# Attention on one Trainium2 core: two steps of the pass in the opposite order of array shapes, and the combined maximum ahead of a low part

## The chip, the cores and the metric

The kernel runs on one core of one Trainium2 chip, in one launch. The metric is the device time of that launch in microseconds (us), as the median of the runs shown. Five engines work side by side, each through its own instructions in order: TensorE (PE, with its weight loads shown apart as PEld), VectorE (DVE), ScalarE (ACT), GpSimd (POOL) and SyncE (SP, which here only issues DMAs). They wait for one another by semaphores that are written out by hand.

## What is computed

One block of a transformer: a layer norm with modulation, causal attention with 16 heads, and a layer norm followed by a mixture of 32 experts, of which each token takes four, with a shared expert. The change touches attention alone. Cut to that:

```python
# x: [4, 1024, 128]; 16 heads of 64
h = _layernorm(x) * (1 + ca) + sa
q, k, v = (einsum('BSE,EHK->BSHK', h, w) for w in (w_q, w_k, w_v))
logits = einsum('BSHK,BMHK->BSHM', q, k) / sqrt(64)        # query S, key M
probs = softmax(logits + causal_mask, axis=3)
out = einsum('BSHM,BMHK->BSHK', probs, v)
x = x + ga * einsum('BSHK,EHK->BSE', out, w_o)
```

## The kernel before

Attention takes the four sequences one after the other, and in each the heads in eight pairs, so that there are 32 passes (`it` 0 to 31), and one closing pass with only the rest of the last pair. A pass has twelve steps, one for each of the twelve units (512 queries by 128 keys) below the diagonal: units 0 to 3 belong to the first 512 queries, units 4 to 11 to the second. Units 0 to 3 and 8 to 11 hold a part of the diagonal and are narrower, the further down the narrower; units 4 to 7 are full.

Step i of pass `it` puts these works of different pairs side by side:

- `scores_t` (line 503): the transposed scores of unit i of this pair, four products for each of the two heads into one of the two buffers of `ps_st`. The two heads hold 64 rows of the array each, which the profile shows as 64\*128. ACT makes the exponentials of it (`exponentials`, line 862) and POOL masks the diagonal block (line 441).
- `scores` (line 526): the scores of the next pair for its maxima, one tile of queries, also 64\*128, into `ps_mx`, of which there is one. Where the tile holds the diagonal, two products of shape 128\*128 add a mask behind it (line 542). DVE takes the maximum (`maxima`, line 1104), and line 529 holds the next `scores` until that is done. `MAXIMA` (line 35) gives the order: tiles of 128 to 512 keys for the first four, then two entries for each of the other four tiles, the full 512 keys first and the part with the diagonal second. Entry m is at step m + 2; entries 10 and 11 fall into steps 0 and 1 of the next pass.
- one work with the full array (128\*128) or none: the projections of q and k for the next pair (steps 0, 1, 3, 4), `turn_max` (the maxima turned, steps 2 and 9), `spread_inverse` and `output` (steps 5 and 6 for the first 512 queries of the pair before, 7 and 8 for the second), and in odd passes the projections of v (steps 10 and 11). All of them go through the one buffer `ps_p`. `add_lanes` (sums of the weights, at steps 9 and 2) has shape 128\*64.
- `values` (line 554): the weights of unit i - 2 times v, two heads with 64 columns of the array each: 128\*64.

TensorE does `scores_t`, `scores`, the full-array work and `values` in this order in every step, and `turn_max` for the next pair behind `values` in step 9. DVE does `add_weights` (line 1160), `maxima`, then the rest of the step: `low_part` (the remainder of a projection that the rounded high part leaves, line 1093), `split_max` (line 1112: for the second 512 queries it takes the smaller of two entries, rounds it and keeps the remainder), `invert`, `scale_rows`, `add_up`. ACT does the exponentials first in each step, and then copies: `high_part`, `shift_out`, `sum_out`, `raw_out`, `v_out`. SP carries the sums to lanes and the inverses back (`invert`, line 376).

Of the kernel before, what the change touches and what calls it, by code (L numbers as in the profile page):

```python
# [13 lines left out]
P = 128  # L14
# [5 lines left out]
BANK = 512  # L20
TILES = S // P
ALL = B * TILES
PAIRS = HEADS // 2
HK = HEADS * KQ
CH = S // BANK
CT = BANK // P
# [6 lines left out]
UNITS = [(ch, kb) for ch in range(CH) for kb in range(CT * (ch + 1))]  # L33
STEPS = len(UNITS)
MAXIMA = [(t, 0, (t + 1) * P, True) for t in range(CT)] + [
    m for t in range(CT, TILES) for m in ((t, 0, BANK, False), (t, BANK, (t + 1) * P - BANK, True))]
PROJECTIONS = ((KEYS, 0), (QUERIES, 0), (QUERIES, 1), (KEYS, 1))
PROJECT_AT = (0, 1, 3, 4)
MAX_TERMS = 1
DIAGONALS = CH * CT  # L40
ADDS = STEPS - CH
RING = 4
M_AT, PV_AT = 2, 2

ROUTER_PASS, STATS_PASS, ROOT_PASS, LOGIT_PASSES, ROUTE_PASS = 2, 17, 18, (18, 20), 25
SCATTER_AT = (ROUTE_PASS + 2) * STEPS + 9
# [236 lines left out]
def attention(nc, sem, xs, mod, ident, mean, rstd, x_tok, c, wmod, w_q, w_k, w_v, w_o, sorted_h, zeros_in, h2,  # L283
# [6 lines left out]
    with ExitStack() as ctx:  # L290
# [82 lines left out]
        with nc.Block() as block:  # L373
# [98 lines left out]
            def _(pe):  # L472
                mm, tr = nc.tensor.matmul, nc.tensor.transpose

                def wait(on, value):

                    if not isinstance(value, int) or value > 0:
                        pe.wait_ge(on, value)
# [47 lines left out]
                def scores(it, par, m, banks=ps_mx):  # L526

                    t, c0, n, diagonal = MAXIMA[m]
                    wait(max_done, it * STEPS + m - (it == 0 and 0 < m < STEPS - M_AT))
                    if m in (0, CT, CT + 1):  # L530
                        wait(hi_done if MAX_TERMS == 1 else qk_ready, it * 4 + {0: 2, CT: 3, CT + 1: 4}[m])
                    width = max(n, 2 * P)
                    qs, ks = slice(t * P, (t + 1) * P), slice(c0, c0 + width)
                    terms = ((q_hi[:, par, qs], k_hi[:, par, ks]), (q_hi[:, par, qs], k_lo[:, par, ks]),
                             (q_lo[:, par, qs], k_hi[:, par, ks]))[:MAX_TERMS]
                    for k, (queries, keys) in enumerate(terms):
                        for hd, rows in enumerate(heads):
                            last = mm(banks[:, hd, 0:width], queries[rows], keys[rows], start=k == 0,  # L538
                                      stop=k == len(terms) - 1)
                    if diagonal:  # L540
                        for hd in range(2):
                            last = mm(banks[:, hd, n - P:n], ident_bf[:], mask_bf[:], start=False, stop=True,  # L542
                                      skip_group_check=True)
                    last.then_inc(m_full, 1)
# [139 lines left out]
                def one_pass(b, r, cur, nxt, prv, turn):  # L684
                    it = b * PAIRS + r
# [1 line left out]
                    closing = r == PAIRS  # L687
                    filling = nxt and par == 1
                    v_base = b * (2 * PAIRS) + (r + 1) * 2
                    for i in range(STEPS):  # L690
                        if cur:
                            scores_t(it, par, i)
                        m = i - M_AT
                        if m >= 0 and nxt:
                            scores(it + 1, 1 - par, m)
                        if m < 0 and cur:
                            scores(it, par, STEPS + m)


                        if i == 0 and nxt:  # L700
                            if par == 0:
# [87 lines left out]
                            turn_h(1, ps_p, h if b + 1 < B - 1 else spare)  # L789


                        v = i - PV_AT
                        if v >= 0 and cur:
                            values(it, p, v, b * (2 * PAIRS) + r // 2 * 4 + 4)
                        if v < 0 and prv:
                            values(it - 1, (r - 1) % PAIRS, STEPS + v)
                        if i == 2 and prv:
                            if cur:
                                wait(shift_done, it * CH + 2)
# [22 lines left out]
            def _(act):  # L822
# [21 lines left out]
                def ht_high(n, ch, src):  # L844
                    wait(ht_full, n + ch + 1)
                    nc.scalar.copy(ht_hi[:, ch * BANK:(ch + 1) * BANK], src).then_inc(ht_hi_done, 1)
# [95 lines left out]
                def one_pass(b, r, cur, nxt, prv, turn):  # L942
                    it = b * PAIRS + r
                    par = r % 2
                    filling = nxt and par == 1
                    v_base = b * (2 * PAIRS) + (r + 1) * 2
                    buf = (r + 1) // 2 % 2
                    for i in range(STEPS):
                        if cur:
                            exponentials(it, i)  # L950
                        if it == 0 and 3 <= i < 3 + TILES:
                            for b_sq in range(1, B):
                                squares(b_sq, [t for t in range(TILES) if 3 + ((b_sq - 1) * TILES + t) // 3 == i])
                        if it == 1 and i == 1:
                            act.wait_ge(var_done, 2)
                            nc.scalar.activation(var[:, TILES:ALL], var[:, TILES:ALL], ACT.Sqrt).then_inc(root_done, 1)
                        if it == 0 and i in (6, 8):
                            output_weights_out(i // 2 - 3)
                        if it == STATS_PASS and i >= CT:
                            squares2(i // TILES, range(i % CT * 2, i % CT * 2 + 2))  # L960
                        if it == ROOT_PASS and i == 1:
                            act.wait_ge(var_done, 3)
                            nc.scalar.activation(var[:, 0:PT], var[:, 0:PT], ACT.Sqrt).then_inc(root_done, 1)
                        if it == ROUTE_PASS and i == 8:
                            part.exponentials(nc, act, weight)
                        if nxt and i in PROJECT_AT:
                            high_part(it + 1, 1 - par, PROJECT_AT.index(i))
                        if i == 2 and cur:
                            shift_out(it, 1)
                        if i == 9 and cur:  # L970
                            sum_out(it, 0)
                        if it == ROUTER_PASS and i == 10:
                            wait(wot_full, 3)
                            nc.scalar.copy(part.rwt[:], ps_p[:, 0:E]).then_inc(wot_copied, 1)
                        if it in LOGIT_PASSES and i >= 10:
                            turned_out(LOGIT_PASSES.index(it), i - 10)
                        if it == ROUTE_PASS + 1 and i == 11:
                            wait(part.place_full, 1)
                            nc.scalar.copy(part.place[:].rearrange("p t e -> p (t e)"), ps_p[:]).then_inc(placed_done, 1)
                        if i in (10, 11) and filling:  # L980
                            v_out(v_base, buf, (i - 10) * 2)
                        if i in (10, 11) and turn:
                            ht_high(b * CH + CH, i - 10, ps_p[:])
                        if i == 9 and nxt:
                            shift_out(it + 1, 0)
                        if i == PV_AT + CT - 1 and cur:
                            raw_out(it, par, 0)
                        if i == PV_AT - 1 and prv:
                            raw_out(it - 1, 1 - par, 1)
                        if i == 2 and prv:  # L990
                            sum_out(it - 1, 1)
                        if i in (10, 11) and filling:
                            v_out(v_base, buf, (i - 10) * 2 + 1)
# [5 lines left out]
            def _(dve):  # L999
# [272 lines left out]
                def one_pass(b, r, cur, nxt, prv, turn):  # L1272
                    it = b * PAIRS + r
                    par = r % 2
                    closing = r == PAIRS
                    for i in range(STEPS):
                        if it == 0 and i < B - 1:
                            means(i + 1)
# [24 lines left out]
                            logits_out(LOGIT_PASSES.index(it), 0)  # L1303
                        if it - 1 in LOGIT_PASSES and i == 0:
                            logits_out(LOGIT_PASSES.index(it - 1), 1)
                        if i > 0 and cur:
                            add_weights(it, par, i - 1)
                        if i == 0 and prv:
                            add_weights(it - 1, 1 - par, STEPS - 1)
                        m = i - M_AT  # L1310
                        if m >= 0 and nxt:
                            maxima(it + 1, m)
                        if m < 0 and cur:
                            maxima(it, STEPS + m)
                        if nxt and i in PROJECT_AT:
                            low_part(it + 1, 1 - par, PROJECT_AT.index(i))
                        if i == M_AT - 1 and cur:
                            split_max(it, 1)
                        if i == 4 and prv:
                            invert(it - 1, 1)  # L1320
                        if i == 5 and prv:
# [6 lines left out]
                            scale_rows(it - 1, 1 - par, 1)  # L1328
                        if i == 8 and prv:
                            add_up(it - 1, (r - 1) % PAIRS, 1)  # L1330
                        if i == 10 and closing:
                            finish(b, 1)
                        if i == 11 and cur:
# [634 lines left out]
```

## Time and profile before

| | |
|---|---|
| median of 3 runs | 1599.62 us (1597.04 to 1602.89) |
| the profiled execution | 1602.42 us, its span 1600.7 us |
| mean granted clock of TensorE | 0.968 |
| busy: PE, DVE, ACT, POOL | 92%, 74%, 43%, 24% of the span |

Attention reaches from about 80 us to 1200 us of the span; behind it lie the routing and the experts. In a timeline each row has the start in us, the duration in us, the engine, the line, the operation with its output and inputs, the shape of the array for TensorE, and how many instructions were merged into the row. A matmul's recorded duration overlaps that of the next, since they are pipelined; what one costs is the distance from its start to the start of the next. A bracket at the end is the idle time in front of a row and what ended it.

### The profile page before, as it was taken

To read this page: it belongs to the slowest core of one execution; us is meant where nothing else is said; L and a number is where in the kernel's file an instruction comes from. 1 tells how busy PE (TensorE), PEld (TensorE's weight loads), DVE (VectorE), ACT (ScalarE), POOL (GpSimd) and SP (SyncE) were. 2 spreads that over 40 slices of the span, in tenths; PEclk is the share of its full clock that TensorE was granted. 3 is DMA by queue.
4 is the path that set the end of the run, shared out by engine and by line. 5 is a ranking of instruction groups with operands and counts; after the bars stand their busy time and mean duration, and the time that the engine had idled before them with its cause. 6 is when DMAs were issued, how large, how long until landed. Compare 5 with 4: busy or idle time off the path is not lost. (4 is left out here: it accounts for less than half of the span.)

```text
span 1600.7 us, 27390 instructions
## 1 busy us (share of the span) xinstructions
PE 1475.2 (92%) x9278; PEld 856.4 (54%) x9281; DVE 1180.4 (74%) x2223; ACT 694.2 (43%) x1207; POOL 376.6 (24%) x543
## 2 busy tenths in 40 slices
PE   5999999999999999999999999999997649999995
PEld 3454555454555545455555454545543428778783
DVE  7867677878677787877777879796774655555788
ACT  4654444444444444464444444444442524334221
POOL 1101000001001010000000101017840027557573
PEclk9999999999999999999999999999998659999998
DMA  9100000000000000000000000001100526557312
GB/s 355 77 2 2 2 2 2 2 2 2 2 1 2 1 2 2 2 2 2 2 2 2 1 2 2 2 5 41 43 24 1 148 67 198 172 168 192 104 53 81
DMA packets 111834, 70.79 MB, mean 44 GB/s; under 512 B 32672, under 2 KB 103904, under 8 KB 111712
## 3 DMA queue, kind: packets, MB, share of 16 engines
q1 hardware_dynamic: 103376, 51.98, 11.2%
q0 software_dynamic: 8192, 16.79, 3.7%
q8 instruction: 76, 1.25, 0.3%
q10 hardware_dynamic: 144, 0.39, 0.1%
q14 instruction: 46, 0.38, 0.1%
HBM read 32.70 MB, written 35.65 MB: 43 GB/s over the span
## 5 line engine op out<-in xcount | busy, mean ns | idle before, releaser
L1109 DVE TENSOR_REDUCE part_max<-ps_mx 128x2 f32<-128x256 f32 (+1 forms) x379 | 363.3, 959 | 179.1 <-PE ps_mx L542 111.9
L870 ACT ACTIVATE probs_t<-ps_st 128x1024 f32<-128x1024 f32 (+3 forms) x384 | 311.5, 811 | 409.4 <-PE ps_st L522 365.6
L441 POOL TENSOR_SCALAR_AFFINE_SELECT probs_t<-probs_t 128x256 f32<-128x256 f32 x256 | 113.1, 442 | 1012.0 <-ACT probs_t L870 1011.7
L567 PE MATMUL ps_o<-probs_t,v_two 128*64 128x512 f32 (+3 forms) x1536 | 331.2, 510 | 0.1
L1179 DVE TENSOR_TENSOR sums<-sums,probs_t 128x1024 f32<-128x1024 f32 (+3 forms) x256 | 218.7, 854 | 31.7 <-POOL probs_t L441 26.1
L522 PE MATMUL ps_st<-q_hi,k_hi 64*128 64x512 f32 (+2 forms) x768 | 174.3, 450 | 1.4 <-DVE part_max L1109 1.4
L522 PEld LDWEIGHTS ps_st<-q_hi,k_hi 64*128 64x128 f32 x768 | 71.7, 183 | 190.3 <-issue 154.7
L567 PEld LDWEIGHTS ps_o<-probs_t,v_two 128*64 128x64 f32 x1536 | 78.9, 135 | 142.4 <-issue 105.8
L538 PE MATMUL ps_mx<-k_hi,q_hi 64*128 64x256 f32 (+1 forms) x758 | 136.8, 357 | 12.9 <-DVE part_max L1109 9.3
L1644 POOL DMA_INDIRECT fetched<-sorted_y,slot x128 | 122.2, 955 | 69.5 <-issue 38.4
L522 PE MATMUL ps_st<-shift,ones_r 64*128 64x512 f32 (+2 forms) x768 | 134.1, 345 | 0.0
L522 PE MATMUL ps_st<-q_lo,k_hi 64*128 64x512 f32 (+2 forms) x768 | 134.0, 345 | 0.0
L522 PE MATMUL ps_st<-q_hi,k_lo 64*128 64x512 f32 (+2 forms) x768 | 133.8, 345 | 0.0
L1718 PE MATMUL ps_b<-gate_up,x_t 128*128 x384 | 101.5, 387 | 0.4 <-ACT x_t L1778 0.2
L538 PEld LDWEIGHTS ps_mx<-k_hi,q_hi 64*128 64x128 f32 x758 | 72.0, 185 | 35.0 <-DVE part_max L1109 24.0
L1912 DVE COPY hid_t<-ps_d 128x256 f32<-128x256 f32 x96 | 40.7, 424 | 67.2 <-PE ps_d L1726 64.7
L1634 POOL DMA_INDIRECT sorted_h<-h_second,slot x64 | 61.3, 958 | 87.8 <-POOLq L1383 68.6
L587 PE MATMUL ps_p<-ot,wot 128*128 128x512 f32 x128 | 73.9, 660 | 4.6 <-DVE ot L1147 3.3
L522 PEld LDWEIGHTS ps_st<-shift,ones_r 64*128 64x128 f32 x768 | 72.8, 185 | 8.6
L522 PEld LDWEIGHTS ps_st<-q_hi,k_lo 64*128 64x128 f32 x768 | 72.6, 185 | 8.5
L428 POOL DMA_INDIRECT sorted_h<-h_first,slot x64 | 73.2, 1144 | 16.7 <-issue 16.2
L1179 DVE TENSOR_TENSOR sums<-probs_t 128x768 f32<-128x768 f32 x64 | 74.1, 1158 | 0.0
(313 smaller groups left out, 2405.3 us busy)
## 6 DMA issues: line engine op xcount, KB each, us to landing
sorted_h<-h_first SPq DMA_DIRECT2D x24, 512.0 KB, 6.1
rows<-sorted_h SPq DMA_DIRECT2D x48, 256.0 KB
sorted_y<-y_rows SPq DMA_DIRECT2D x48, 256.0 KB, 2.4
xs<-in_L_attn_x_BSE SPq DMA_DIRECT2D x4, 512.0 KB, 9.7
inv_row<-inv_parts SPq DMA_DIRECT2D x128, 4.0 KB
raw<-in_L_ffn_gate_w SPq DMA_DIRECT2D x8, 256.0 KB, 3.1
raw<-in_L_ffn_up_w SPq DMA_DIRECT2D x8, 256.0 KB, 3.4
raw<-in_L_ffn_down_w SPq DMA_DIRECT2D x8, 256.0 KB, 4.0
```

The source lines that it names most:

```text
L428: nc.gpsimd.indirect_dma_start(sorted_h[0], bass.IndirectOffsetOnAxis(ap=slot[:, t, j:j + 1], axis=0), h2[:, t, :], None).then_inc(scatter ...
L441: nc.gpsimd.affine_select(out=d, in_=d, compare_op=ALU.is_ge, fill=0.0, base=0, pattern=[[0, 2], [1, P]], channel_multiplier=-1).then_inc( ...
L522: last = mm(ps_st[:, u % 2, hd, off:BANK], keys[rows], queries[rows], start=n == 0, stop=n == len(terms) - 1)
L538: last = mm(banks[:, hd, 0:width], queries[rows], keys[rows], start=k == 0, stop=k == len(terms) - 1)
L567: last = mm(ps_o[cols, off:BANK], v_two[:, p // 2 % 2, kb, p % 2, cols], probs_t[:, u % RING, hd, off:BANK], start=(kb == 0), stop=(kb == ...
L587: mm(ps_p[:], wot[:, p, :], ot[:, ch, :], start=True, stop=True).then_inc(op_full, 1)
L870: nc.scalar.activation(probs_t[:, u % RING, :, off:BANK], ps_st[:, u % 2, :, off:BANK], ACT.Exp).then_inc(exp_done, 1)
L1109: nc.vector.tensor_reduce(part_max[:, :, m], banks[:, :, 0:n], AX.X, ALU.max, negate=True).then_inc(max_done, 1)
L1179: nc.vector.tensor_tensor(total[:, :, off:BANK], before[:, :, off:BANK], slot[:, :, off:BANK], ALU.add).then_inc(added, 1)
L1634: nc.gpsimd.indirect_dma_start(sorted_h[1], bass.IndirectOffsetOnAxis(ap=slot[:, PT + t, j:j + 1], axis=0), h[1][:, t, :], None).then_inc( ...
L1644: nc.gpsimd.indirect_dma_start(fetched[:, t, j, :], None, sorted_y[g], bass.IndirectOffsetOnAxis(ap=slot[:, g * PT + t, j:j + 1], axis=0)) ...
L1718: last = mm(ps_b[:, k % 2, r * 2 * H:(r + 1) * 2 * H], x_t[:, k % 2, r, :], gate_up[:, expert(four, k, r), :].rearrange("p a c -> p (a c)" ...
```

## The change

Steps 7 and 9 of every pass take TensorE's works in the opposite order: `values` first, then the full-array work (or `add_lanes`), then `scores`, then `scores_t`. In the other ten steps the order stays. The other engines follow: ACT's exponentials of steps 7 and 9 go behind the copies of these steps (in step 9 behind `sum_out`, and still ahead of `shift_out`); DVE's `maxima` of steps 7 and 9 go behind `scale_rows`, and `add_weights` of steps 7, 8, 9 and 10 go to the end of their step's list or near it. `MAXIMA` gives the part with the diagonal first and the full 512 keys second, so that the entries of steps 7 and 9 have no mask; with this, entry 4 waits for the last high part. In step 1 `split_max` for the second 512 queries goes in front of `low_part`.

```diff
-    m for t in range(CT, TILES) for m in ((t, 0, BANK, False), (t, BANK, (t + 1) * P - BANK, True))]
+    m for t in range(CT, TILES) for m in ((t, BANK, (t + 1) * P - BANK, True), (t, 0, BANK, False))]
...
+REVERSED = (7, 9)
...
-                    if m in (0, CT, CT + 1):
-                        wait(hi_done if MAX_TERMS == 1 else qk_ready, it * 4 + {0: 2, CT: 3, CT + 1: 4}[m])
+                    if m in (0, CT):
+                        wait(hi_done if MAX_TERMS == 1 else qk_ready, it * 4 + {0: 2, CT: 4}[m])
...
+                    for i in range(STEPS):
+                        if i in REVERSED:
+                            times_v(i)
+                        else:
+                            turned(i)
+                            for_maxima(i)
...
+                        if i in REVERSED:
+                            for_maxima(i)
+                            turned(i)
+                        else:
+                            times_v(i)
...
-                        if cur:
+                        if cur and i not in REVERSED:
                             exponentials(it, i)
...
+                        if cur and i in REVERSED:
+                            exponentials(it, i)
                         if i == 9 and nxt:
                             shift_out(it + 1, 0)
...
+                        if i not in REVERSED and i - 1 not in REVERSED:
+                            add_up_weights(i)
+                        if i not in REVERSED:
+                            reduce_maxima(i)
+                        if i == M_AT - 1 and cur:
+                            split_max(it, 1)
                         if nxt and i in PROJECT_AT:
                             low_part(it + 1, 1 - par, PROJECT_AT.index(i))
-                        if i == M_AT - 1 and cur:
-                            split_max(it, 1)
...
+                        if i in REVERSED:
+                            reduce_maxima(i)
+                        if i in REVERSED or i - 1 in REVERSED:
+                            add_up_weights(i)
```

Here `turned` calls `scores_t`, `for_maxima` calls `scores`, `times_v` calls `values`, `reduce_maxima` calls `maxima` and `add_up_weights` calls `add_weights`, each with the arguments that stood in the loop before.

## Rows read from the trace of the kernel before

**Rows 1.** Stretch of attention: busy us (count) by engine, clock, DMA share, GB/s

```profile
400.00:600.00 200.00, 195.52 (x1283) 102.68 (x1283) 149.79 (x236) 92.87 (x137) 19.79 (x46) 1.00 0.02 2
```

**Rows 2.** Waits from 80 to 1200 us: waiter, releaser, total us, times, longest

```profile
PE ps_p L550 <- DVE turned_max L1128: 19.8, 31, 1.0
...
PE ps_mx L538 <- DVE part_max L1109: 7.0, 21, 0.6
...
PEld ps_p L482 <- ACT shift L850: 3.8, 15, 0.3
```

**Rows 3.** Timeline of PE, steps 6 to 9 of one pass

```profile
531.96 0.39 PE L538 MATMUL ps_mx<-k_hi,q_hi 64*128 64x512 f32 x2
532.28 1.12 PE L587 MATMUL ps_p<-ot,wot 128*128 128x512 f32 x2
533.34 1.08 PE L567 MATMUL ps_o<-probs_t,v_two 128*64 128x512 f32 x4
534.35 0.50 PE L522 MATMUL ps_st<-q_hi,k_hi 64*128 64x512 f32 x2
534.68 0.39 PE L522 MATMUL ps_st<-q_lo,k_hi 64*128 64x512 f32 x2
534.91 0.40 PE L522 MATMUL ps_st<-q_hi,k_lo 64*128 64x512 f32 x2
...
535.59 0.28 PE L542 MATMUL ps_mx<-mask_bf,ident_bf 128*128 128x128 bf16 x2
535.68 0.48 PE L582 MATMUL ps_p<-inv_row,spread 128*128 128x512 f32 x1
...
541.55 0.29 PE L542 MATMUL ps_mx<-mask_bf,ident_bf 128*128 128x128 bf16 x2
541.76 1.08 PE L576 MATMUL ps_p<-sums,ones_c 128*64 128x512 f32 x4
542.67 1.03 PE L567 MATMUL ps_o<-probs_t,v_two 128*64 128x512 f32 x4
543.63 0.66 PE L550 MATMUL ps_p<-ident,turned_max 128*128 128x128 f32 x4
```

**Rows 4.** Timeline of PEld in step 9 of that pass

```profile
542.25 0.14 PEld L567 LDWEIGHTS ps_o<-probs_t,v_two 128*64 128x64 f32 x2 [0.28 <-issue]
```

**Rows 5.** Timeline of PE, steps 1 and 2 of the next pass

```profile
555.11 0.40 PE L538 MATMUL ps_mx<-k_hi,q_hi 64*128 64x512 f32 x2
...
558.47 0.63 PE L550 MATMUL ps_p<-ident,turned_max 128*128 128x128 f32 x4 [0.61 <-DVE turned_max L1128]
```

**Rows 6.** Timeline of DVE, the same steps

```profile
555.76 1.23 DVE L1109 TENSOR_REDUCE part_max<-ps_mx 128x2 f32<-128x1024 f32 x1 [0.62 <-PE ps_mx L542]
557.14 0.69 DVE L1100 SCALAR_TENSOR_TENSOR q_lo<-ps_p,q_hi 128x512 fp32r<-128x512 f32 x1 [0.16 <-ACT q_hi L836]
...
558.15 0.17 DVE L1128 TENSOR_TENSOR turned_max<-least,turned_max 128x8 fp32r<-128x8 f32 x1
```

**Rows 7.** Timeline of ACT, steps 9 and 10, then step 1

```profile
541.54 0.81 ACT L870 ACTIVATE probs_t<-ps_st 128x768 f32<-128x768 f32 x1 [2.17 <-DVE sums L1179]
...
544.33 0.58 ACT L850 CAST shift<-ps_p 128x512 fp32r<-128x512 f32 x1 [0.85 <-PE ps_p L550]
...
556.51 0.60 ACT L836 ACTIVATE q_hi<-ps_p 128x512 fp32r<-128x512 f32 x1 [0.39 <-PE ps_p L484]
```

**Rows 8.** Timeline of DVE, steps 7 and 8

```profile
536.73 0.68 DVE L1147 TENSOR_TENSOR ot<-ps_p,ot_raw 128x512 f32<-128x512 f32 x1
...
538.58 1.23 DVE L1109 TENSOR_REDUCE part_max<-ps_mx 128x2 f32<-128x1024 f32 x1
```

**Rows 9.** Timeline of SP's DMA queue in step 5

```profile
530.04 1.05 SPq L384 DMA_DIRECT2D inv_row<-inv_parts  x2
```

**Rows 10.** Timeline of PE, step 6 of a pass with extra work on DVE

```profile
569.97 0.50 PE L538 MATMUL ps_mx<-k_hi,q_hi 64*128 64x512 f32 x2 [0.22 <-DVE part_max L1109]
570.57 1.12 PE L587 MATMUL ps_p<-ot,wot 128*128 128x512 f32 x2
```

More of the change, by code:

```diff
@@ L689, in one_pass, with turned, for_maxima, times_v @@
                     v_base = b * (2 * PAIRS) + (r + 1) * 2
-                    for i in range(STEPS):
+                    def turned(i):
                         if cur:
                             scores_t(it, par, i)
[L693 to L697, printed above, removed]
+                    def for_maxima(i):
+                        if i >= M_AT and nxt:
+                            scores(it + 1, 1 - par, i - M_AT)
+                        if i < M_AT and cur:
+                            scores(it, par, STEPS + i - M_AT)
+                    def times_v(i):
+                        if i >= PV_AT and cur:
+                            values(it, p, i - PV_AT, b * (2 * PAIRS) + r // 2 * 4 + 4)
+                        if i < PV_AT and prv:
+                            values(it - 1, (r - 1) % PAIRS, STEPS + i - PV_AT)
+                    for i in range(STEPS):
[4 more added lines that the diff above has]
+                            for_maxima(i)
                         if i == 0 and nxt:
@@ L789, in one_pass @@
                             turn_h(1, ps_p, h if b + 1 < B - 1 else spare)
[L792 to L796, printed above, removed]
+                        if i in REVERSED:
[3 more added lines that the diff above has]
+                            times_v(i)
                         if i == 2 and prv:
@@ L1275, in one_pass, with reduce_maxima, add_up_weights @@
                     closing = r == PAIRS
+                    def reduce_maxima(i):
+                        if i >= M_AT and nxt:
+                            maxima(it + 1, i - M_AT)
+                        if i < M_AT and cur:
+                            maxima(it, STEPS + i - M_AT)
+                    def add_up_weights(i):
+                        if i > 0 and cur:
+                            add_weights(it, par, i - 1)
+                        if i == 0 and prv:
+                            add_weights(it - 1, 1 - par, STEPS - 1)
                     for i in range(STEPS):
@@ L1305, in one_pass @@
                             logits_out(LOGIT_PASSES.index(it - 1), 1)
[L1306 to L1314, printed above, removed]
+                        if i not in REVERSED and i - 1 not in REVERSED:
[4 more added lines that the diff above has]
+                            split_max(it, 1)
                         if nxt and i in PROJECT_AT:
                             low_part(it + 1, 1 - par, PROJECT_AT.index(i))
-                        if i == M_AT - 1 and cur:
-                            split_max(it, 1)
                         if i == 4 and prv:
```

## The prediction

> **What bounds the kernel now.** I read the waits first, then the timelines of one odd pass (it has the projections of v) engine by engine. In attention TensorE has no large idle time: of 200 us it is busy for 195.5, at a granted clock of 1.00, the upper of its two levels, 2.4 GHz, while DVE is busy for 149.8 and ACT for 92.9 [rows 1]. So time saved on another engine is worth something only where TensorE waits for it. Two such waits are there: `turn_max` (line 550) for DVE's `turned_max`, 19.8 us in 31 passes, and `scores` (line 538) for the maximum before it, 7.0 us [rows 2]. The rest must come out of what TensorE does while it counts as busy. The reader should therefore look at the distances between starts in its timeline, and see that the same matmul costs more at the border between two shapes of the array.
>
> **What a border costs.** Call 64\*128 R, 128\*64 C, 128\*128 F. The first pair of `scores_t` takes 0.33 us, the next 0.23: entering R costs 0.10. `scores` in front of `output` takes 0.32, so leaving R for F costs 0.09. `values` between F and R takes 1.01; `add_lanes`, of the same size, between F and C 0.91; `values` between C and F 0.96. So leaving C costs 0.10, entering it 0.05, and the bare work is 0.86. The mask pair takes 0.09 in front of another F and 0.21 in front of C: leaving F costs 0.12. `spread_inverse` behind a mask takes 0.41 (535.68 to `values` at 536.09, which is 0.86 plus both borders before the next block), of which 0.23 is the stream and 0.12 the exit, so entering F from F costs 0.06; from C no row shows it, and 0.10 is the bound from above, by the other entries. All of this is from [rows 3].
>
> **Part 1, the shapes.** From step 6 to the start of step 10 the order was R F C, R F C, R F C, R F C F, R (the F in front of the last C is the mask alone). It becomes R F C, C F R, R F C, C R F, R. Thirteen borders become nine. Gone are two C to R (2 x 0.20), two F to C (2 x 0.17) and one R to F (0.09); one F to R is new (0.22). That is 0.83 - 0.22 = 0.61 us a pass, less 0.04 for `spread_inverse`, which now follows C: 0.57. The widths in these steps stay the same in sum: two full entries of the maxima and two with the diagonal, before and after. Steps 10, 11, 0 and 1 swap a masked and an unmasked entry, and what one step gains the other loses; where a mask stands, an F follows it in most cases.
>
> The Trainium skill (TensorEngine Tiling (Array Packing), Key Properties) says that changing the tiling mode drains the array, and TensorE: Matmul & The Clock Gate (Step-by-step: what each phase is for) gives a drain of about 128 cycles, 53 ns at 2.4 GHz. By an estimate from these two pages four borders would be worth 0.21 us a pass and not 0.57, and the forecast below would be 1590. The rows show 0.15 to 0.22 us for a border, and I go by them.
>
> **Part 2, `split_max` ahead of `low_part`.** In step 1 DVE takes entry 11 from 555.76 to 556.99, waits 0.16 for ACT's `q_hi`, does the low part from 557.14 and then `split_max`, whose last instruction ends at 558.32; `turn_max` starts 0.15 later, at 558.47 [rows 5, 6]. `turn_max` needs both (the low part frees `ps_p`), so the order between the two saves only the wait on ACT. But entry 11 now has no mask: its product ends at 555.51 [rows 5], and the maximum can start 0.05 later, at 555.56 instead of 555.76. It ends at 556.79; `split_max` takes 0.57 behind it with 0.05 for the semaphore (557.83, the end of the low part, to 558.32 is 0.49, and it overlaps by 0.08), to 557.41. ACT's `q_hi` is there at 557.11 [rows 7], so the low part doesn't wait and ends at about 558.02. `turn_max` starts at 558.17: 0.30 earlier. The bounds are 0.20 (the earlier start alone) and 0.36 (the whole wait on ACT besides), since the three works of 1.23, 0.57 and 0.69 still stand in a row on DVE.
>
> **Part 3, what is given back.** (a) In step 9 `shift_out` now stands behind the exponentials of unit 9, which start when `scores_t` ends, about 0.12 us into `turn_max`, and take 0.81 [rows 7]. So it starts about 1.01 after the start of `turn_max` instead of 0.70 (543.63 to 544.33) [rows 3, 7], 0.31 later. Queued behind it is only ACT's next exponential; who waits for it are the projections of v in the odd passes, whose weight loads already waited for `shift_out` in 15 passes [rows 2]. They have little slack, so this costs 0.1 to 0.3 in half the passes. (b) Entry 9 is now 1024 elements wide in the maximum (1.23 us [rows 8]) instead of 768, and in even passes only `values` and one `scores_t` (about 0.80 and 1.04) lie between it and the next `scores`. Counting DVE's queue (two `add_weights` ahead of it), the maximum comes between 0.1 early and 0.2 late. (c) In step 7 `scale_rows` and then the maximum of entry 5 hang on `spread_inverse`: 0.48 + 0.05 + 0.60 (0.68 less an overlap of 0.08) + 1.23 + 0.05 = 2.41 us from its start [rows 3, 8]. TensorE needs until the next `scores` 0.45 + 0.33 + 8 pairs of 0.23 = 2.62. It fits by 0.2; cost nothing, or up to 0.1 where the weight load comes late. (d) `spread_inverse` is wanted about 0.4 us earlier in the pass (535.25 in place of 535.68). Its rows come by SP's DMA, issued until 531.09 [rows 9]; its landing is not in the rows, so the cost lies between 0 and 0.4. I take 0, since the issue ends over 4 us ahead. SP's and POOL's queues keep their order; `add_lanes` comes 0.7 us earlier, so `sum_out` and SP's first DMA do too. POOL's masking of unit 9 comes about 1.7 us later in step 9, and nothing needs it before step 11, except in the three passes at the end in which POOL also scatters; there `add_weights` may wait, 2 us in all at most. (e) Moving `values` ahead costs nothing: the exponentials of its unit are two steps old. For (a) to (c) I take 0.2 us a pass, between 0 and 0.6.
>
> **The sum.** 0.57 + 0.30 - 0.20 = 0.67 us a pass, in 31 passes (the count of the wait, [rows 2]) 20.8 us. The profiled execution, 1602.42 us (its span 1600.7 and 1.7 around it), would become 1581.6. The median is 2.8 us below that execution, so the forecast against it is 1599.62 - 20.8 = 1579 us, with 1570 to 1587 as this case's own range (nothing given back: 27 us; 0.25 a pass more: 13 us).
>
> **The rivals.**
> Weights aren't loaded ahead: at the two new C to C borders (units 4 to 5 and 6 to 7) the next `values` would pay exit and entry as before, 2 x 0.15, so the gain is 0.36 a pass, 11 us: 1588. Against it stands one row: at 542.25 weights of `values` are loaded while `add_lanes` still runs, at a border from C to C [rows 4]. For it: both units use the same 128 rows. The Trainium skill (TensorE: Matmul & The Clock Gate, What overlaps and what doesn't) has weight loads overlap with running matmuls only where the row group differs, which would bring exactly this; the row speaks against it here.
>
> One stall eats it: the maximum of entry 5 comes late in every pass by (c) or (d), TensorE restarts, and the gain is gone. A stall of this kind costs 0.22 idle and 0.28 in a slower `scores` (0.60 instead of 0.32), 0.50 together [rows 10, 3]: 0.67 - 0.50 = 0.17 a pass, 5 us: 1594 to 1599.
>
> DVE becomes the bound, and the kernel slower: `ps_mx` is one buffer, and steps 6 to 10 hold nearly all of DVE's wide works. If both the `scores` of step 8 and that of step 0 stall, and the projections of v or `output` behind them once more, each by 0.50, a pass loses 1.5 against 0.87 gained, 0.6 x 31 = 20 us: 1619. It decides from the point where DVE reaches `scale_rows` of step 7 over 0.9 us after `spread_inverse` ends. Against it: by the same working DVE stands idle for about a microsecond there, as `add_weights` was moved out of its way. For it: in passes with extra work on DVE such stalls are there today [rows 10].
>
> The change doing nothing for the shapes (borders cost the same in the new places) leaves Part 2 alone: 0.10 x 31 = 3 us, 1596, and goes with "same".
>
> **How the numbers follow.** About 0.3% (4.8 us) is what a measurement of this kernel can tell from no change. Forecast 0.60; weights or drain smaller 0.16; better than the forecast's range 0.02; one stall or no effect 0.13; slower 0.09. Faster is 0.60 + 0.16 + 0.02 = 0.78, same 0.13, slower 0.09. The range from 1569 to 1597 leaves out the slower case, the end of the stall's and the better one, under 0.2.
>
> **What would show it.** Right: `scores_t` of step 8 begins with 0.23 and not 0.33; `values` of unit 4 and 6 cost about 0.91, unit 7 about 0.86; `turn_max` of step 2 idles about 0.3 us less; steps 6 to 9 last about 12.7 us instead of 13.3. Wrong: `scores` of step 8 or step 0 waiting for `part_max` in ordinary passes; line 582 waiting for its row; weights of line 567 loaded only when the unit before has ended.

## The result, and the profile after

The changed kernel takes 1574.38 us (median of 4 runs, 1573.41 to 1574.83) against 1599.39 before (median of 4 runs, one more than in the table above, 1597.04 to 1602.89): a ratio of 0.984, with a 95% interval of 0.9827 to 0.9854. The forecast was 1579. Its profiled execution took 1574.09 us, with a span of 1572.3.

The first lines of the page after:

```profile
span 1572.3 us, 27360 instructions
PE 1451.0 (92%) x9280; PEld 862.1 (55%) x9281; DVE 1180.2 (75%) x2223; ACT 686.9 (44%) x1207; POOL 401.1 (26%) x543
```

TensorE was busy for 1475.2 us before and DVE for 1180.4. So the same work of TensorE takes 24 us less of busy time, as it would if what was saved stood at the borders of the shapes and was counted as busy. POOL was busy for 376.6 us before and now for 24 us more; the last section comes back to that.

A measure for all runs: each pass has two `turn_max`, in step 2 and step 9. The distance from the first to the second (steps 2 to 9) I call the first part of a pass, and that from step 9 to step 2 of the next pass the second part. The starts of TensorE's `turn_max` in the timeline after, around the odd pass that the forecast was worked on:

```profile
499.88 0.66 PE L552 MATMUL ps_p<-ident,turned_max 128*128 128x128 f32 x4
...
511.20 0.66 PE L552 MATMUL ps_p<-ident,turned_max 128*128 128x128 f32 x4 [0.26 <-DVE q_lo L1121]
...
533.37 0.66 PE L552 MATMUL ps_p<-ident,turned_max 128*128 128x128 f32 x4
...
547.88 0.66 PE L552 MATMUL ps_p<-ident,turned_max 128*128 128x128 f32 x4 [0.26 <-DVE q_lo L1121]
```

The second part behind an odd pass is 547.88 - 533.37 = 14.51 us; before it was 558.47 - 543.63 = 14.84 [rows 5, 3]. The first part is 533.37 - 511.20 = 22.17; before it was 22.79. Behind an even pass the second part is 511.20 - 499.88 = 11.32, where it was 11.36. I count from step 9 of the first pass on (71.85 before, 70.37 after). Over the 30 passes behind the first one, the first parts are 24.1 us shorter in sum and the second parts 2.1. The second part of the first pass is 1.5 us longer (13.04 before, 14.51 after): there `scores` waits for the maximum, as the timeline of TensorE after shows.

```profile
78.27 0.51 PE L540 MATMUL ps_mx<-k_hi,q_hi 64*128 64x512 f32 x2 [1.46 <-DVE part_max L1130]
```

So from step 9 of the first pass to the last `turn_max` it is 1103.0 us instead of 1127.6: this stretch of attention is 24.6 us shorter, and that is nearly the whole of the result.

**The shapes.** The timeline of TensorE after, steps 6 to 9 of that pass, which answers to [rows 3]:

```profile
522.34 0.28 PE L540 MATMUL ps_mx<-k_hi,q_hi 64*128 64x256 f32 x2
522.55 0.29 PE L544 MATMUL ps_mx<-mask_bf,ident_bf 128*128 128x128 bf16 x2
522.67 1.08 PE L589 MATMUL ps_p<-ot,wot 128*128 128x512 f32 x2
523.68 1.94 PE L569 MATMUL ps_o<-probs_t,v_two 128*64 128x512 f32 x8
525.55 0.50 PE L584 MATMUL ps_p<-inv_row,spread 128*128 128x512 f32 x1
525.98 0.50 PE L540 MATMUL ps_mx<-k_hi,q_hi 64*128 64x512 f32 x2
526.32 0.40 PE L524 MATMUL ps_st<-q_hi,k_hi 64*128 64x512 f32 x2
...
527.02 0.39 PE L524 MATMUL ps_st<-shift,ones_r 64*128 64x512 f32 x2
527.25 0.39 PE L524 MATMUL ps_st<-q_hi,k_hi 64*128 64x512 f32 x2
527.48 0.40 PE L524 MATMUL ps_st<-q_lo,k_hi 64*128 64x512 f32 x2
...
529.51 1.94 PE L569 MATMUL ps_o<-probs_t,v_two 128*64 128x512 f32 x8
531.27 1.03 PE L578 MATMUL ps_p<-sums,ones_c 128*64 128x512 f32 x4
532.24 0.50 PE L540 MATMUL ps_mx<-k_hi,q_hi 64*128 64x512 f32 x2
```

`values` of units 4 and 5 are one row of eight instructions, 523.68 to 525.55, 1.87 us where two apart cost 2 x 1.01; units 6 and 7 take 1.76 in front of `add_lanes`, which is 0.91 and 0.85 (the third pair of this block starts at 530.42). The weights of unit 5 are loaded ahead, while unit 4 runs; its first product starts at 524.59:

```profile
524.17 0.14 PEld L569 LDWEIGHTS ps_o<-probs_t,v_two 128*64 128x64 f32 x2 [0.28 <-issue]
```

`scores_t` of step 8 starts at 527.25 with 0.23 us to its second pair, not 0.33.

**The wait of `turn_max`.** The waits of TensorE after, from 60 to 1180 us, which answer to [rows 2]:

```profile
PE ps_mx L540 <- DVE part_max L1130: 12.9, 23, 1.5
PE ps_p L552 <- DVE q_lo L1121: 9.2, 28, 0.8
...
PE ps_p L584 <- DVE attn_t L1178: 1.4, 6, 0.4
```

`turn_max` waits 9.2 us (and 1.0 once for `turned_max`) instead of 19.8, and now for the low part, which is last. `scores` waits more for the maximum than before: 12.9, where the kernel before has 7.4 from 60 us on.

### The profile page after: what moved, and what is told of

It reads as the page before. It is cut to its first block and busy times, and to the rows that moved or that the text cites. A ratio compares the mean times of both kernels' runs of the same rounds, so it can differ in the third digit from the quotient of the medians.

```text
span 1572.3 us, 27360 instructions
## 1 busy us (share of the span) xinstructions
PE 1451.0 (92%) x9280; PEld 862.1 (55%) x9281; DVE 1180.2 (75%) x2223; ACT 686.9 (44%) x1207; POOL 401.1 (26%) x543
## 3 DMA queue, kind: packets, MB, share of 16 engines
q1 hardware_dynamic: 103376, 51.98, 11.4%
## 5 line engine op out<-in xcount | busy, mean ns | idle before, releaser
L1130 DVE TENSOR_REDUCE part_max<-ps_mx 128x2 f32<-128x1024 f32 (+1 forms) x379 | 361.1, 953 | 150.9 <-PE ps_mx L544 89.4
L889 ACT ACTIVATE probs_t<-ps_st 128x1024 f32<-128x1024 f32 (+3 forms) x384 | 307.9, 811 | 340.5 <-PE ps_st L524 336.6
L443 POOL TENSOR_SCALAR_AFFINE_SELECT probs_t<-probs_t 128x256 f32<-128x256 f32 x256 | 141.9, 555 | 961.6 <-ACT probs_t L889 958.5
L569 PE MATMUL ps_o<-probs_t,v_two 128*64 128x512 f32 (+3 forms) x1536 | 318.6, 507 | 0.1
L524 PE MATMUL ps_st<-q_hi,k_hi 64*128 64x512 f32 (+2 forms) x768 | 164.7, 425 | 1.5 <-DVE part_max L1130 1.5
L540 PE MATMUL ps_mx<-k_hi,q_hi 64*128 64x512 f32 (+1 forms) x758 | 142.8, 372 | 17.4 <-DVE part_max L1130 14.4
L874 ACT COPY sum_row<-ps_p 128x512 f32<-128x512 f32 x64 | 37.5, 587 | 136.2 <-PE ps_p L578 136.2
L524 PEld LDWEIGHTS ps_st<-q_lo,k_hi 64*128 64x128 f32 x768 | 73.1, 186 | 3.9
```

What stands on the lines that cost most here:

```text
L443: nc.gpsimd.affine_select(out=d, in_=d, compare_op=ALU.is_ge, fill=0.0, base=0, pattern=[[0, 2], [1, P]], channel_multiplier=-1).then_inc( ...
L524: last = mm(ps_st[:, u % 2, hd, off:BANK], keys[rows], queries[rows], start=n == 0, stop=n == len(terms) - 1)
L569: last = mm(ps_o[cols, off:BANK], v_two[:, p // 2 % 2, kb, p % 2, cols], probs_t[:, u % RING, hd, off:BANK], start=(kb == 0), stop=(kb == ...
L889: nc.scalar.activation(probs_t[:, u % RING, :, off:BANK], ps_st[:, u % 2, :, off:BANK], ACT.Exp).then_inc(exp_done, 1)
L1130: nc.vector.tensor_reduce(part_max[:, :, m], banks[:, :, 0:n], AX.X, ALU.max, negate=True).then_inc(max_done, 1)
```

## The experiments

Each kernel ran beside the kernel before on the same chip, and its ratio is against those runs: 1599.39 us for the changed kernel, 1599.81 for the next four rows, 1599.88 for the four after them, 1602.14 for the last. The last three columns are distances between starts of `turn_max`: medians over the passes without extra work on DVE (some fifteen, of which only four are even), and the whole from step 9 of the first pass to the last.

| kernel | time, us | ratio (95%) | first part | second part, odd / even | whole |
|---|---|---|---|---|---|
| before | 1599.39 | | 22.79 | 14.84 / 11.36 | 1127.6 |
| changed | 1574.38 | 0.9827 to 0.9854 | 22.16 | 14.51 / 11.32 | 1103.0 |
| split late | 1585.80 | 0.9888 to 0.9940 | 22.13 | 14.87 / 11.67 | 1113.8 |
| split only | 1594.41 | 0.9952 to 0.9981 | 22.82 | 14.63 / 11.14 | 1122.9 |
| masks swapped | 1599.68 | 0.9981 to 1.0008 | 22.81 | 14.64 / 11.30 | 1126.0 |
| step 7 alone | 1574.05 | 0.9807 to 0.9860 | 22.34 | 14.51 / 11.00 | 1102.0 |
| maximum first | 1571.84 | 0.9813 to 0.9855 | 22.17 | 14.51 / 10.99 | 1098.9 |
| sums in front | 1588.55 | 0.9913 to 0.9946 | 22.15 | 14.51 / 11.32 | 1117.5 |
| step 11 too | 1576.61 | 0.9832 to 0.9873 | 22.16 | 14.48 / 10.93 | 1104.4 |
| step 11 too, sums in front | 1588.57 | 0.9914 to 0.9947 | 22.17 | 14.48 / 11.32 | 1119.7 |
| values apart | 1585.49 | 0.9886 to 0.9921 | 22.34 | 14.49 / 11.31 | 1110.6 |

**Split late: the order of `split_max` undone.**

```diff
                         if nxt and i in PROJECT_AT:
                             low_part(it + 1, 1 - par, PROJECT_AT.index(i))
+                        if i == M_AT - 1 and cur:
+                            split_max(it, 1)
```

(and the same two lines taken away above `low_part`.)

> The changed kernel with one part undone: in step 1 the low part stands ahead of split_max again. Theory (both are needed by turn_max, and the order saves DVE's wait on ACT's q_hi): q_hi is ready 0.35 us after entry 11's maximum has ended (510.19 against 509.84 in the changed kernel's trace), so turn_max of step 2 starts 0.2 to 0.36 us later in 31 passes, 6 to 11 us: 1581 to 1585. Rival (the gain at turn_max comes from entry 11 having no mask, the order is worth nothing): within 1 us of 1574.4.

It took 1585.80. The second parts are 0.36 and 0.35 us longer than in the changed kernel, and thereby where they were before the change or worse (14.87 against 14.84). So the mask-free entry 11 alone gives `turn_max` nothing. DVE in this kernel:

```profile
513.38 1.23 DVE L1130 TENSOR_REDUCE part_max<-ps_mx 128x2 f32<-128x1024 f32 x1 [0.41 <-PE ps_mx L540]
514.91 0.69 DVE L1121 SCALAR_TENSOR_TENSOR q_lo<-ps_p,q_hi 128x512 fp32r<-128x512 f32 x1 [0.30 <-ACT q_hi L855]
```

The maximum ends earlier, but the low part waits 0.30 us for ACT, where it waited 0.16 before [rows 6]: what the entry gains, the wait takes.

**Split only: that order alone, on the kernel before.**

> The kernel before with split_max ahead of the low part in step 1 and nothing else. Theory: only the wait of 0.16 us on ACT goes, 0.15 to 0.2 us in 31 passes, 5 to 6 us: 1593 to 1595, and TensorE still idles 0.4 us or more before turn_max. Rival (split_max was what made turn_max wait, so the whole 0.61 us goes): 1580.

1594.41, the expected 5 us. The second parts are 0.21 us shorter, and TensorE's wait is left at

```profile
PE ps_p L550 <- DVE q_lo L1100: 12.0, 28, 0.7
```

The order is worth 0.2 us where entry 11 has a mask and 0.36 where it has none. The first parts are as before, so this order has no share in what the change gains there.

**Masks swapped: the reversed steps with the old order of `MAXIMA`.**

```diff
-    m for t in range(CT, TILES) for m in ((t, BANK, (t + 1) * P - BANK, True), (t, 0, BANK, False))]
+    m for t in range(CT, TILES) for m in ((t, 0, BANK, False), (t, BANK, (t + 1) * P - BANK, True))]
```

> The changed kernel with the old order of the maxima's entries, so that the masked entries fall into steps 7, 9, 11 and 1 again: in steps 7 and 9 the mask (128*128) now stands between two works of shape 64*128. Theory of border prices: a border into F and one out of it in each of the two steps, 0.09 + 0.22 each, 0.6 us a pass; entry 11 has its mask again, 0.2 us; the late maximum of even passes is gone, 0.3 us in half the passes. Together 0.65 us in 31 passes, 20 us: 1594. Rival (the mask is small and costs its stream alone wherever it stands): 1574 to 1580.

1599.68: nothing is left. The first part is 22.81, that of the kernel before, so the mask between `scores` and `scores_t` takes back the whole 0.65 us of the reversal. It adds two borders in each of the two steps, and nine become thirteen again, as before the change; the orders on DVE and ACT stay those of the changed kernel, so the gain of the first part in ordinary passes does not come from these alone. TensorE in step 7 of this kernel:

```profile
502.15 0.39 PE L540 MATMUL ps_mx<-k_hi,q_hi 64*128 64x256 f32 x2
502.47 0.28 PE L544 MATMUL ps_mx<-mask_bf,ident_bf 128*128 128x128 bf16 x2
502.68 0.50 PE L524 MATMUL ps_st<-q_hi,k_hi 64*128 64x512 f32 x2
```

The mask costs 0.21 us here and 0.12 in front of `output` (522.55 to 522.67 above), and the products on either side of it are longer. In even passes the late maximum did not go away, which was expected of it with the narrower entry, but only about half of it is left: the second part is 11.30, where "split only" has 11.14. `scores` of step 0 starts 0.05 us late there and takes 0.43 instead of 0.33. The run "maximum first" says what the rest comes from.

**Step 7 alone: `REVERSED = (7,)`.**

> The changed kernel with step 7 alone reversed, step 9 as it was (with the new order of entries). Theory of border prices: ten borders from step 6 to 10 instead of nine, and of these the C to R border ahead of step 9 is in both; what is added is R to C with C to F in place of R to F, about 0.15 us a pass, 5 us; add_weights of step 9 stands in front again, so the late maximum in even passes goes, 0.3 us in half of them, 4.5 us back: 1573 to 1579. Rival (each reversed step is worth half of the shapes' gain, 0.3 us): 1584.

1574.05. The first part is 0.18 us longer than with both steps, where 0.15 was worked out; the second part in even passes is 0.32 shorter. The two cancel: with the new order of entries, reversing step 9 adds no time and saves none.

**Maximum first: DVE's order in step 11.**

```diff
-                        if i not in REVERSED and i - 1 not in REVERSED:
+                        if i not in REVERSED and i - 1 not in REVERSED and i != 11:
                             add_up_weights(i)
                         if i not in REVERSED:
                             reduce_maxima(i)
+                        if i == 11:
+                            add_up_weights(i)
```

> The changed kernel with one edit on DVE: in step 11 the maximum of entry 9 stands ahead of add_weights. Theory (in even passes scores of step 0 waits because two moved add_weights, 1.77 us, stand in front of that maximum): the maximum starts about 0.6 us earlier, the 0.3 us that even passes lose at step 0 come back in 10 to 15 passes, 3 to 5 us: 1570 to 1571. Rival (the loss comes from the width of entry 9 or from elsewhere): 1574.

1571.84, with even second parts of 10.99 instead of 11.32 and 4.1 us less in the whole. Since the times of the two overlap, both were timed again side by side.

> The kernel with the maximum of step 11 ahead of add_weights once more, to part it from the changed kernel. Theory (two add_weights stand in front of that maximum in even passes): 3 to 5 us below the changed kernel in the same job. Rival (the first comparison lay within the scatter): within 1 us of it.

> The changed kernel itself, beside the two below on the same chip. Every theory: 1574 within 2 us.

1572.04 (1571.48 to 1575.35) against 1577.09 (1574.91 to 1577.87), ratios to the kernel before of 0.9824 (0.9805 to 0.9842) and 0.9845 (0.9827 to 0.9863). The intervals of the ratios overlap; the whole from `turn_max` to `turn_max` is 1098.9 against 1103.0 in both comparisons. The cause in the changed kernel, TensorE and then DVE, step 11 and step 0 of an even pass:

```profile
505.03 0.40 PE L524 MATMUL ps_st<-shift,ones_r 64*128 64x512 f32 x2
505.47 0.50 PE L540 MATMUL ps_mx<-k_hi,q_hi 64*128 64x512 f32 x2
505.91 0.29 PE L544 MATMUL ps_mx<-mask_bf,ident_bf 128*128 128x128 bf16 x2
```

```profile
502.51 1.77 DVE L1200 TENSOR_TENSOR sums<-sums,probs_t 128x768 f32<-128x768 f32 x2
504.20 1.22 DVE L1130 TENSOR_REDUCE part_max<-ps_mx 128x2 f32<-128x1024 f32 x1
```

`scores` should follow at 505.26 and starts at 505.47, and then takes 0.44 instead of 0.33: 0.32 us in all. It waits for the maximum that ends at 505.42, and that one waited for two `add_weights` in a row. With the maximum first, the same two engines show

```profile
503.86 0.40 PE L524 MATMUL ps_st<-shift,ones_r 64*128 64x512 f32 x2
504.09 0.39 PE L540 MATMUL ps_mx<-k_hi,q_hi 64*128 64x512 f32 x2
504.42 0.29 PE L544 MATMUL ps_mx<-mask_bf,ident_bf 128*128 128x128 bf16 x2
```

```profile
501.34 0.95 DVE L1200 TENSOR_TENSOR sums<-sums,probs_t 128x768 f32<-128x768 f32 x1
502.38 1.23 DVE L1130 TENSOR_REDUCE part_max<-ps_mx 128x2 f32<-128x1024 f32 x1
503.52 0.68 DVE L1200 TENSOR_TENSOR sums<-sums,probs_t 128x512 f32<-128x512 f32 x1
```

**Sums in front: `add_weights` of steps 7 and 9 ahead again.**

```diff
-                        if i not in REVERSED and i - 1 not in REVERSED:
+                        if i - 1 not in REVERSED:
                             add_up_weights(i)
...
-                        if i in REVERSED or i - 1 in REVERSED:
+                        if i - 1 in REVERSED:
                             add_up_weights(i)
```

> The changed kernel with add_weights of steps 7 and 9 at the front of their steps on DVE again, as before the change; those of steps 8 and 10 stay behind. Theory: in step 7 it takes 1.14 us where DVE idles for 1.17 ahead of scale_rows, in step 9 it takes 1.14 where DVE idles for 1.34 ahead of the maximum, so both are free, DVE runs 1.1 us ahead from step 10 on, and the late maximum of even passes goes: 1569 to 1571. Rival (the work in front of scale_rows makes the maximum of entry 5 late, scores of step 8 stalls): 0.2 to 0.5 us a pass the other way, 1576 to 1585.

1588.55, 14 us slower than the changed kernel; both halves of my theory fell, and the loss is above the rival's 1576 to 1585 too. In ordinary passes nothing changes at all: the first part is 22.15, and even second parts stay at 11.32, as the two `add_weights` in front of entry 9's maximum are those of steps 10 and 11, and this kernel leaves that of step 10 behind its own maximum. The loss stands in the passes with extra work on DVE: the first part of a pass with the next sequence's layer norm is 24.93 instead of 23.79, that of a pass that closes a sequence 24.13 instead of 23.02. TensorE and DVE there:

```profile
569.00 0.39 PE L524 MATMUL ps_st<-shift,ones_r 64*128 64x512 f32 x2
570.92 0.39 PE L540 MATMUL ps_mx<-k_hi,q_hi 64*128 64x256 f32 x2 [1.53 <-DVE part_max L1130]
```

```profile
566.78 1.22 DVE L1038 TENSOR_TENSOR h_first<-h_first,mod 128x1024 f32<-128x1024 f32 x1
567.91 1.22 DVE L1200 TENSOR_TENSOR sums<-sums,probs_t 128x1024 f32<-128x1024 f32 x1
569.05 0.68 DVE L1168 TENSOR_TENSOR ot<-ps_p,ot_raw 128x512 f32<-128x512 f32 x1
569.65 1.22 DVE L1130 TENSOR_REDUCE part_max<-ps_mx 128x2 f32<-128x1024 f32 x1
```

The layer norm's step has filled the idle time ahead of `scale_rows` already, `add_weights` comes on top, and the maximum of entry 5 ends 1.9 us after `scores_t` of step 8 has begun its last pair. In the changed kernel the same place of the same pass loses 0.40 us:

```profile
566.37 0.39 PE L540 MATMUL ps_mx<-k_hi,q_hi 64*128 64x256 f32 x2 [0.40 <-DVE part_max L1130]
```

**Step 11 too: `REVERSED = (7, 9, 11)`.**

> The changed kernel with step 11 reversed too, on all engines, by the same rule. Theory of border prices: in even passes the C to R and R to C borders around step 11 go, 0.20 + 0.14, 16 passes, 5 us; in odd passes the projections of v keep the count at six; add_weights of step 11 goes behind the maximum, so the late maximum goes too, 3 to 5 us: 1564 to 1568. Rival (the scores of step 11 and step 0 now lie closer, and DVE's maximum between them becomes the bound): 1574 or more.

1576.61. Even second parts are 10.93, and "maximum first" alone reaches 10.99: of the 0.34 us that the two borders should be worth, 0.06 is seen. TensorE does run the borders away, `scores_t` of steps 11 and 0 without a gap, but then waits for DVE, which runs without a gap from there to the low part of step 1:

```profile
506.11 0.83 DVE L1200 TENSOR_TENSOR sums<-sums,probs_t 128x512 f32<-128x512 f32 x1
...
507.74 1.22 DVE L1130 TENSOR_REDUCE part_max<-ps_mx 128x2 f32<-128x1024 f32 x1
508.88 0.68 DVE L1119 TENSOR_TENSOR k_lo<-ps_p,k_hi 128x512 fp32r<-128x512 f32 x1
509.56 1.23 DVE L1130 TENSOR_REDUCE part_max<-ps_mx 128x2 f32<-128x1024 f32 x1
```

The whole is 1104.4, above the changed kernel: against "maximum first" the three second parts in passes with the next sequence's layer norm are 1.4 us longer each, and one first part, in the pass in which the routing begins, 1.7. A kernel with step 11 reversed and the sums in front took 1588.57, as the sums in front alone do:

> Steps 7, 9 and 11 reversed, with add_weights of these three at the front of their steps. Theory: as the kernel with step 11 alone added, 1564 to 1568, since DVE runs ahead by the two free add_weights; the add_weights of step 11 waits for POOL's mask of unit 10 and is there in time. Rival (the front place of add_weights costs at scores of step 8 or of step 0): 1572 or more.

**Values apart: one border more, on TensorE alone.** In step 7 `spread_inverse` stands ahead of `values`, so that C F C R takes the place of C C F R.

```diff
                         if i in REVERSED:
-                            times_v(i)
+                            if i != 7:
+                                times_v(i)
...
                         if i in REVERSED:
+                            if i == 7:
+                                times_v(i)
                             for_maxima(i)
                             turned(i)
```

> The changed kernel with one edit on TensorE: in step 7 spread_inverse stands ahead of values instead of behind it, so that values of units 4 and 5 don't follow each other any more; all other orders stay. One border more (C F C R in place of C C F R). Theory of border prices: 0.12 + 0.05 for F to C and 0.20 for C to R, less 0.22 for F to R, 0.15 us a pass, and up to 0.1 because spread_inverse now waits for add_up: 4 to 8 us above the changed kernel in the same job. Rival (the adjacency of two values is worth nothing, the gain of step 7 came from scores_t alone): within 1 us of it.

1585.49, 8.4 us above the changed kernel beside it (1577.09; 4 to 8 expected), and the first part is 0.18 us longer (0.15 expected). TensorE, steps 6 and 7:

```profile
528.04 1.08 PE L569 MATMUL ps_o<-probs_t,v_two 128*64 128x512 f32 x4
529.04 0.50 PE L584 MATMUL ps_p<-inv_row,spread 128*128 128x512 f32 x1
529.48 1.08 PE L569 MATMUL ps_o<-probs_t,v_two 128*64 128x512 f32 x4
530.49 0.50 PE L540 MATMUL ps_mx<-k_hi,q_hi 64*128 64x512 f32 x2
```

Two `values` of 1.00 and 1.01 stand where one block of 1.87 stood. The rest of the loss is in passes with extra work on DVE, most of whose first parts are 0.36 to 0.76 us longer. The waits of TensorE show `spread_inverse` waiting for `add_up` (DVE's `attn_t`) 6.6 us in sum, against 1.4 in the changed kernel:

```profile
PE ps_p L584 <- DVE attn_t L1181: 6.6, 6, 1.2
```

## Why the prediction held, and where it did not

- **Part 1, the shapes: right, a little small.** 0.57 us a pass were forecast and 0.62 to 0.66 measured in ordinary passes. Steps 6 to 9 took 12.65 us, where about 12.7 was given as the mark. The term that was too small: `output` behind a mask takes 1.01 and behind `scores` 1.06 (532.28 to 533.34 [rows 3]), and it now stands behind a mask in both its steps. That a border costs about 0.15 to 0.2 is shown twice apart from the change, by "values apart" (0.18 for one more) and by "step 7 alone" (0.18 where 0.15 was worked out). In passes with extra work on DVE the first part gained more, 0.98 and 1.12: there `add_weights` went out of the way of `scale_rows`, as "sums in front" shows by putting it back. The forecast had no term for that.
- **The estimate from the drain** in the Trainium skill (TensorE: Matmul & The Clock Gate, Step-by-step: what each phase is for), 0.21 us a pass, is a third of what the trace has, 0.62 to 0.66. The rows show the cost of a border in two places: a longer last product ahead of it, and a longer first pair behind it [rows 3]. What makes these products longer was not tried.
- **Part 2: the size right, its parts wrong.** 0.30 forecast, 0.33 measured behind odd passes. But the text held that the earlier start alone was worth 0.20 and the order at most 0.16. "Split late" shows that the earlier start alone is worth nothing, since the low part then waits longer for ACT, and that the order is worth 0.36 once entry 11 has no mask. The step that failed here is the lower bound, 0.20: it moved one work of DVE forward and left the wait of the next as it was.
- **Part 3 (a), `shift_out`: wrong.** It was put at 0.1 to 0.3 us in half the passes and costs nothing. ACT's rows after:

```profile
533.48 0.81 ACT L889 ACTIVATE probs_t<-ps_st 128x768 f32<-128x768 f32 x1 [0.54 <-PE ps_st L524]
534.18 0.58 ACT L869 CAST shift<-ps_p 128x512 fp32r<-128x512 f32 x1
```

`shift_out` starts 0.70 after the exponentials and not 0.89, since the two overlap at their end; it is done at 534.76, and the projection of v starts at 534.89, 1.52 after `turn_max` (533.37), against 1.49 before.
- **Part 3 (b), the late maximum in even passes: there, and dearer.** It was put between 0.1 early and 0.2 late; it costs 0.32 us, which is why even second parts gained 0.04 and not 0.36. The idle time, 0.21, is that of the upper bound; the term left out is the other 0.11, by which `scores` is slower behind it. Both reasons given have a share. Without the `add_weights` of step 10, which was moved behind its maximum and now stands in a row with that of step 11, nothing is lost: "step 7 alone" and "maximum first" have the wide entry and 11.00 and 10.99. With it, the narrow entry of "masks swapped" loses 0.16, the wide one 0.32.
- **Part 3 (c) and (d): nothing, as taken.** In ordinary passes `scores` of step 8 follows at once, and `spread_inverse` waited for `add_up` (1.4 us in all), never for its DMA.
- **The sum: near, and in part by luck.** 20.8 us were forecast; the measured stretch of attention gained 24.6. The first parts gained 24.1, where Part 1 makes 0.57 x 31 = 17.7. The second parts gained 0.6 (2.1, less the 1.5 of the first pass), where 0.30 less 0.20 makes 3.1. So a Part 1 that was too small, above all in passes with extra work on DVE, and a giving-back that was too small made up for each other in part. Behind odd passes all of Part 2 came; behind even passes next to nothing, and the second parts of the three passes that close a sequence even got 0.67 to 1.33 us longer. The two profiled executions differ by 28.3, and 3.7 are left over. Of these, 0.85 is the first part of the first pass (22.37 before, 21.52 after). 0.6 lies in front of that pass's `turn_max` of step 2, at 49.48 before and 48.85 after; the changed kernel run a second time had it at 50.41, so this is scatter. The other 2.2 stand behind the last `turn_max`, and there behind the last `output`, from where it is 365.6 us to the end before and 363.2 after; "split only", in which nothing is changed there, has 362.6, so this is scatter too.
- **The rivals.** Weights not loaded ahead: excluded by 1.87 us for two `values` in a row, and by the weights of unit 5, loaded 0.42 us ahead of its first product. The rule of the Trainium skill (TensorE: Matmul & The Clock Gate, What overlaps and what doesn't), that a weight load overlaps with running matmuls only where the row group differs, is contradicted by this row, as both units use the same 128 rows. One stall in every pass: none at `scores` of step 8 in ordinary passes, and the smaller one at step 0 is (b). DVE as the bound: it happens, with eleven first parts that are 1.1 us or more longer, and "sums in front" shows the whole mechanism at the place the rival named, with 1.53 us of idle time at one `scores`; the moved `add_weights` is what keeps it away.

## What to carry to other kernels

Where TensorE counts as busy all the time, compare the distance between starts of the same matmul inside a block and at its ends: a change of the array's shape cost 0.15 to 0.2 us here on average, and reversing the order of single steps makes equal shapes meet without any less work. A small product of a third shape, such as a mask, can give all of it back, so choose where it falls. When one engine's order changes, take the queue of the next one through again, work by work: what was hidden there (a sum ahead of a maximum) decides in the passes that are fullest.

## What the runs showed of the hardware that was not expected

POOL's mask of a diagonal block took 0.41 us at the median in both kernels, but 0.57 in the mean after the change against 0.44 before (attention, up to 1050 and 1075 us):

```profile
L443 POOL TENSOR_SCALAR_AFFINE_SELECT probs_t<-probs_t 128x256 f32<-128x256 f32 x216 | 122.7, 568 | 859.5 <-ACT probs_t L889 856.9
```

One of them took 1.08 us from 511.39, while DVE's `add_weights` (0.95 from 511.25) ran beside it. This is the pattern in both traces (100 to 1000 us, masks that stand in a row alone). 70 masks took over 0.46 us, and beside every one of them DVE ran a TENSOR_TENSOR none of whose tiles is a `ps_` one, for at least 0.23 us. Of the 275 masks that took 0.41 to 0.46, nine had such a neighbour for more than 0.1 us. Beside a maximum, which reads `ps_mx`, most took 0.41 (mean 0.41 before, 0.42 after). So the mean rose as the masks came to stand beside other work of DVE; no run was made to try this.

TensorE's weight loads waited for the mask 35 times, for 11.4 us in sum (before 26 times, 9.6 us), and DVE's `add_weights` twice, 1.6 us (before 22 times, 8.7 us); TensorE's matmuls show no wait for it.
